# A decoder layer with a mixture of experts: rows fetched by indirect loads, slots inverted by one-hot products, scan projections in other units

### What does this kernel compute?

```python
# B, L, D = 4, 512, 256; T = B*L = 2048 tokens
x1 = layernorm(x + mamba(x))              # selective scan: 512 channels x 16 states
x2 = layernorm(x1 + attention(x1, ctx))   # 16 heads, distance bias, masks
# mixture of experts, E = 8 experts, 2 per token
logits = silu(x2 @ rw1 + rb1) @ rw2 + rb2
_, idx = top_k(logits, 2)
gate = softmax(of the two logits)
y = sum_k gate[k] * (silu(x2 @ we1[idx[k]] + be1[idx[k]]) @ we2[idx[k]] + be2[idx[k]])
out = layernorm(2 * x2 + y)
```

### Which lines change?

The row fetch is turned round. The 32 indirect stores, the fill and the plain loads are gone. x2 is stored to DRAM in token order, batch by batch. The pair held by each slot is computed: with the slot's upper bits (its tile) and lower 7 bits (its row) as one-hots, a product over all pairs, accumulated in PSUM in 32 steps, gives for every row and tile the pair's mark and four times its partition. From these `fetch` (the token's row) and `place_of` (where the result goes) are computed for all 39 tiles, and GpSimd loads each tile's rows by an indirect load, four tiles ahead, behind the indirect store of a tile's results. Apart from that, the projections of the scan stand in other units.

```diff
-        place_of = sb("place_of", [P, 4], U32)
+        fetch = sb("fetch", [P, TILES], U32)
+        place_of = sb("place_of", [P, TILES], U32)
-        xs = place([2, W])
+        xs = place([4, D])
...
-        OUT = range(3, 3 + 2 * TT, 2)
-        Z_AT = (10, 16, 21, 26)
-        SILU_AT = (13, 18, 24, 29)
+        OUT = (2, 5, 8, 10)
+        Z_AT = (13, 18, 24, 29)
+        SILU_AT = (15, 20, 26, 31)
-        MEANS_AT, SCALE_AT, NORM_AT = 13, 18, (20, 21, 23, 26)
-        GATE_AT = (15, 20, 25)
+        MEANS_AT, SCALE_AT, NORM_AT = 13, 18, (21, 23, 24, 28)
+        GATE_AT = (17, 22, 28)
...
+        def store_x2(engine, b):
+            engine.wait_ge(x2_done, TT * (b + 1))
+            engine.dma_start(x2_rows[b * L:(b + 1) * L].rearrange("(p t) d -> p t d", p=P),
+                             x2[:, b * TT:(b + 1) * TT, :]).then_inc(st_x2, 16)
...
-            def load_rows(j, s):
-                sp.dma_start(xs[:, s], row_tile(sorted_x, j)).then_inc(ld_xs[s], 16)
...
+            for k in range(TOP):
+                pe.wait_ge(hot_done, k + 2)
+                pe.wait_ge(marked_done, 2)
+                for n in range(k * NT, (k + 1) * NT):
+                    last = nc.tensor.matmul(bank[7][:, 0:2 * TILES], hot_row[:, n, :], marked[:, n].rearrange("p s j -> p (s j)"),
+                                            start=n == 0, stop=n == TOP * NT - 1)
+            last.then_inc(id_mm, 1)
...
             pe.wait_ge(tile_done, 1)
-            pe.wait_ge(slot_done, 1)
+            pe.wait_ge(fetch_done, 1)
...
+            store_x2(act, B - 1)
             act.wait_ge(route, 12)
             nc.scalar.activation(e2, e2, ACT.Exp).then_inc(e2_done, 1)
+            act.wait_ge(hot_done, 1)
+            nc.scalar.activation(marked[:, :, 1, :], hot_tile, ACT.Identity, scale=four).then_inc(marked_done, 1)
...
-            for k in range(TOP):
-                for side in range(2):
...
-                    for t in range(side * NT // 2, (side + 1) * NT // 2):
-                        nc.gpsimd.indirect_dma_start(sorted_x, bass.IndirectOffsetOnAxis(ap=slot_i[:, k, t:t + 1], axis=0),
-                                                     x2row[:, t, :], None).then_inc(scattered[side], 16)
...
+            nc.gpsimd.tensor_tensor(marked[:, :, 0, :], hot_tile, mark.rearrange("p (n o) -> p n o", o=1).broadcast_to(
+                [P, TOP * NT, TILES]), ALU.mult).then_inc(marked_done, 1)
+
+            def fetch_rows(j):
+                nc.gpsimd.indirect_dma_start(xs[:, j % 4, :], None, x2_rows,
+                                             bass.IndirectOffsetOnAxis(ap=fetch[:, j:j + 1], axis=0)).then_inc(ld_xs[j % 4], 16)
+
+            pool.wait_ge(st_x2, 16 * B)
+            pool.wait_ge(fetch_done, 1)
+            for j in range(4):
+                fetch_rows(j)
+            pool.wait_ge(place_done, 1)
+            for j in range(TILES):
                 pool.wait_ge(y_out, SEED + j + 1)
+                nc.gpsimd.indirect_dma_start(results, bass.IndirectOffsetOnAxis(ap=place_of[:, j:j + 1], axis=0),
+                                             ys[:, j % 2, :], None).then_inc(st_ys[j % 2], 16)
+                if j + 4 < TILES:
+                    pool.wait_ge(xs_mm, SEED + j + 1)
+                    fetch_rows(j + 4)
...
-            nc.vector.tensor_copy(slot_i, slot_f).then_inc(slot_done, 1)
+            chain(nc.vector.tensor_copy(slot_i, slot_f.rearrange("p k t -> p (k t)")))
+            chain(nc.vector.tensor_scalar(slot_hi, slot_i, 7, None, ALU.logical_shift_right))
+            chain(nc.vector.tensor_copy(hi_f, slot_hi))
+            chain(nc.vector.tensor_scalar(slot_lo, slot_i, P - 1, None, ALU.bitwise_and))
+            chain(nc.vector.tensor_copy(lo_f, slot_lo))
+
+            def one_hot(dst, numbers, values, n):
+                width = numbers.shape[-1]
+                return nc.vector.tensor_tensor(
+                    dst, numbers.rearrange("p (o w) -> p o w", o=1).broadcast_to([P, n, width]),
+                    values.rearrange("p (n o) -> p n o", o=1).broadcast_to([P, n, width]), ALU.is_equal)
+
+            dve.wait_ge(lg_mm, SEED + B)
+            one_hot(hot_tile, tile_number, hi_f, TOP * NT).then_inc(hot_done, 1)
+            for k in range(TOP):
+                one_hot(hot_row[:, k * NT:(k + 1) * NT, :], row_number, lo_f[:, k * NT:(k + 1) * NT], NT).then_inc(hot_done, 1)
...
+            dve.wait_ge(id_mm, 1)
+            chain(nc.vector.tensor_copy(mark_i, bank[7][:, 0:TILES]))
+            chain(nc.vector.tensor_scalar(group_i, mark_i, 2, None, ALU.logical_shift_right))
+            chain(nc.vector.tensor_scalar(part_i, mark_i, TT - 1, None, ALU.bitwise_and))
+            chain(nc.vector.tensor_scalar(group_f, group_i, float(L), float(-L), ALU.mult, ALU.add))
+            chain(nc.vector.tensor_tensor(row_id, group_f, bank[7][:, TILES:2 * TILES], ALU.add))
+            chain(nc.vector.tensor_tensor(row_id, row_id, part_i, ALU.add))
+            chain(nc.vector.tensor_scalar(second, row_id, float(T), None, ALU.is_ge))
+            chain(nc.vector.scalar_tensor_tensor(second, second, float(-T), row_id, ALU.mult, ALU.add))
+            nc.vector.tensor_scalar(fetch[:, :], second, 0.0, None, ALU.max).then_inc(fetch_done, 1)
+            chain(nc.vector.scalar_tensor_tensor(spared, row_id, 0.0, spare, ALU.is_lt, ALU.mult))
+            nc.vector.tensor_tensor(place_of[:, :], spared, row_id, ALU.add).then_inc(place_done, 1)
...
-                nc.vector.tensor_copy(place_of[:, r:r + 1], xs[:, s, D:W].bitcast(U32)).then_inc(place_done, 1)
```

More of the change, by code:

```diff
@@ L68 @@
 PAIRS = TT // 2
-FILL = (range(0, (TILES + 1) // 2), range((TILES + 1) // 2, TILES))
 W = D + 1
@@ L99, in route_constants @@
     number = np.tile(np.repeat(np.arange(TILES), E), (P, 1))
-    return np.concatenate([before, go_on, full, number], axis=1).astype(np.float32)
+    row = np.tile(np.arange(P), (P, 1))
+    tile = np.tile(np.arange(TILES), (P, 1))
+    mark = np.tile(np.arange(TOP * NT) + TT, (P, 1))
+    four = TT * np.arange(P)[:, None]
+    spare = TOP * T + np.arange(TILES)[None, :] * P + np.arange(P)[:, None] + L
+    return np.concatenate([before, go_on, full, number, row, tile, mark, four, spare], axis=1).astype(np.float32)
 def tail_rows():
@@ L147, in decoder_kernel @@
         ones_pp = sb("ones_pp", [P, P])
-        sorted_x = nc.dram_tensor("sorted_x", (TILES * P, W), F32).ap()
+        x2_rows = nc.dram_tensor("x2_rows", (T, D), F32).ap()
         b_rows = nc.dram_tensor("b_rows", (B * CHUNKS, CHUNK * L), F32).ap()
@@ L202, in decoder_kernel @@
         mark = at[0]
-        fill = place([len(FILL[0]), W])
+        at[0] += 2 * CHUNK * L
         brow = place([L])
@@ L219, in decoder_kernel @@
         Ball = place([NS, L])
-        assert 2 * CHUNK * L <= len(FILL[0]) * W
         hs = place([RH, QN, L])
@@ L232, in decoder_kernel @@
         at[0] = 0
-        x2row = xx[:, :, :].rearrange("p b (t w) -> p (b t) w", t=TT)
-        x2 = x2row[:, :, 0:D]
+        x2 = xx[:, :, :].rearrange("p b (t w) -> p (b t) w", t=TT)[:, :, 0:D]
         x2T = place([DC, T])
@@ L266, in decoder_kernel @@
         at[0] = 0
-        xs = place([2, W])
+        hot_row = place([TOP * NT, P // 2]).bitcast(BF16)
+        hot_tile = place([TOP * NT, (TILES + 1) // 2]).bitcast(BF16)[:, :, 0:TILES]
+        marked = place([TOP * NT, TILES]).bitcast(BF16).rearrange("p n (s j) -> p n s j", s=2)
+        slot_i, slot_lo, slot_hi = (place([TOP * NT]).bitcast(I32) for _ in range(3))
+        lo_f, hi_f = (place([TOP * NT]) for _ in range(2))
+        assert at[0] <= mark_f
+        at[0] = 0
+        taken = place([TOP, NT, E])
+        upto = place([E, NT])
+        count_of = place([E, NT])
+        at[0] = 4 * D + 2 * DC * P
+        mark_i, group_i, part_i = (place([TILES]).bitcast(I32) for _ in range(3))
+        group_f, row_id, second, spared = (place([TILES]) for _ in range(4))
+        assert at[0] <= TOP * NT * P // 2
+        at[0] = 0
+        xs = place([4, D])
         xsT = place([2, DC, P])
@@ L282, in decoder_kernel @@
         number = place([TILES, E])
-        route_cst = arena[:, at[0] - (P + 2 * E * NT + TILES * E):at[0]]
+        row_number = place([P])
+        tile_number = place([TILES])
+        mark = place([TOP * NT])
+        four = place([1])
+        spare = place([TILES])
+        route_cst = arena[:, at[0] - (P + 2 * E * NT + TILES * E + P + 2 * TILES + TOP * NT + 1):at[0]]
         assert at[0] <= mark_f + TT * L
@@ L288, in decoder_kernel @@
         hot2 = place([NT, E])
-        taken = place([TOP, NT, E])
         m1 = place([NT])
@@ L297, in decoder_kernel @@
         both = place([E, NT])
-        upto = place([E, NT])
         slot = place([E, NT])
-        count_of = place([E, NT])
         tiles_of = place([E])
@@ L307, in decoder_kernel @@
         slot_f = place([TOP, NT])
-        slot_i = place([TOP, NT]).bitcast(U32)
         w1 = place([E, DC * FF])
@@ L357, in decoder_kernel @@
```

(58 more changed lines are left out.)

### What did one profiled run look like?

One profiled execution on the slowest core, in us unless ns is written; L12 is line 12 of the kernel. 1 busy time (PEld: TensorE's weight loads), 2 busy tenths in 40 slices (PEclk: granted clock), 3 DMA queues, 4 the chain that ended last, 5 costly groups with the idle time before them and its releaser, 6 DMA issues.

```text
span 1397.2 us, 17492 instructions
## 1 busy us (share of the span) xinstructions
PE 1118.1 (80%) x5042; PEld 617.6 (44%) x5075; DVE 893.7 (64%) x1414; ACT 682.7 (49%) x1190; POOL 595.5 (43%) x334
## 2 busy tenths in 40 slices
PE   6765177778887878887999999999921999999990
PEld 1221033343343333344333434443611999999980
DVE  4888699999998989976766766764230233222325
ACT  2555456546645744633666556666310443444422
POOL 1112598997987988943405023000045112111112
PEclk8887599998999999998999999999965999999995
DMA  5700110300300200027444344120872111111104
GB/s 172 207 1 1 72 69 1 120 6 11 120 0 15 90 30 15 0 85 232 132 119 152 91 139 147 50 60 16 292 273 90 35 38 34 34 37 38 38 23 184
DMA packets 68964, 114.15 MB, mean 82 GB/s; under 512 B 12170, under 2 KB 48970, under 8 KB 66602
## 3 DMA queue, kind: packets, MB, share of 16 engines
q1 hardware_dynamic: 57530, 98.01, 21.6%
q0 software_dynamic: 3408, 9.33, 1.9%
q10 hardware_dynamic: 7976, 6.21, 1.4%
HBM read 83.99 MB, written 31.71 MB: 83 GB/s over the span
## 4 chain that ended last, share of the span: by engine, by line
PE 49%; POOL 14%; issue 12%; DVE 7%; DMA 3%; ACT 3%; ACTq 1%; POOLq 0%; another core or an unknown queue 0%; DVEq 0%; SPq 0%
PE bank L1019 10%; POOL arena L1352 10%; PE bank L1030 10%; PE bank L845 4%; PE bank L749 4%; PE bank L858 4%; PE bank L833 4%; PE bank L847 3%; POOL sorted_x L1427 2%; DVE arena L1524 2%; PE bank L816 2%; PE bank L800 2%; DVE arena L1566 2%; POOL arena L1345 1%; PE bank L872 1%
## 5 line engine op out<-in xcount | busy, mean ns | idle before, releaser
L1352 POOL TENSOR_TENSOR arena<-arena 128x1024 f32<-128x1024 f32 x128 | 297.2, 2354 | 2.5 <-POOL arena L1345 2.2
L1524 DVE TENSOR_TENSOR_SCAN arena<-bank,arena 128x1024 f32<-128x1024 f32 x128 | 290.6, 2280 | 9.0 <-ACT bank L1139 8.6
L749 PE MATMUL bank<-arena,cst 128*128 128x512 f32 x512 | 250.6, 624 | 2.3 <-DVE arena L1548 1.9
L1139 ACT ACTIVATE bank<-arena 128x511 f32 (+1 forms) x256 | 166.0, 681 | 145.3 <-DVE arena L1524 144.9
L1601 DVE CUSTOM_DVE_ANT_0 arena<-bank,arena 128x512 bf16<-128x512 f32 x256 | 173.0, 689 | 94.3 <-PE bank L833 93.3
L1187 ACT ACTIVATE arena<-bank 128x512 f32<-128x512 f32 x256 | 150.8, 598 | 116.4 <-PE bank L847 85.9
L1282 ACT ACTIVATE arena<-bank,arena 128x128 f32<-128x128 f32 x312 | 89.2, 370 | 178.7 <-PE bank L1019 178.7
L725 PE MATMUL bank<-arena,onehot 96*128 (+1 forms) x256 | 82.7, 406 | 109.8 <-DVE arena L1566 96.6
L1433 POOL DMA_INDIRECT results<-arena,place_of x39 | 53.7, 1377 | 237.7 <-DVE arena L1801 237.7
L749 PEld LDWEIGHTS bank<-arena,cst 128*128 128x128 f32 x512 | 101.4, 200 | 104.7 <-issue 85.5
L1019 PE MATMUL bank<-arena 128*128 128x128 f32 x1248 | 147.0, 276 | 0.1
(11 more groups left out here) (183 smaller groups left out, 1457.2 us busy)
## 6 DMA issues: line engine op xcount, KB each, us to landing
arena<-b_rows SPq DMA_DIRECT2D x16, 1024.0 KB, 4.8
arena<-in_we SPq DMA_DIRECT2D x16, 1024.0 KB, 13.0
arena<-oper SPq DMA_DIRECT2D x31, 448.0 KB, 5.2
oper<-arena SPq DMA_DIRECT2D x84, 128.0 KB, 1.9
arena<-sorted_x SPq DMA_DIRECT2D x39, 128.5 KB
arena<-in_mask SPq DMA_DIRECT2D x4, 1024.0 KB, 6.4
arena<-in_maskT SPq DMA_DIRECT2D x4, 1024.0 KB, 5.6
arena<-results SPq DMA_DIRECT2D x8, 512.0 KB, 6.6
```

The lines of the kernel that those rows point to most:

```text
L749: last = nc.tensor.matmul(ybank, ident, hs[:, u % RH, j, :], start=q == 0 and j == 0, stop=q == NQ - 1 and j == QN - 1)
L1139: last = nc.scalar.activation(dA[:, u % RA, j, 1:], delta[:, c, tok(b, L - 1, 1)], ACT.Exp, scale=A_neg[:, c, n:n + 1])
L1352: nc.gpsimd.tensor_tensor(hs[:, u % RH], dx[:, c % 2:c % 2 + 1, :].broadcast_to([P, QN, L]), Ball[:, q * QN:(q + 1) * QN, :], ALU.mult).th ...
L1524: nc.vector.tensor_tensor_scan(h, banks[:, u % RA * QN * L:(u % RA + 1) * QN * L], h, 0.0, ALU.mult, ALU.add).then_inc(scan_done, 1)
```

### What were the times without the change?

| what | us |
|---|---|
| median of 3 runs | 1397.92 (1396.99 to 1399.13) |
| the profiled execution, its own time | 1398.97 |
| its span in the profile | 1397.2 |
| 0 to 161: TensorE / VectorE / GpSimd busy | 88.65 / 118.37 / 32.85 |
| 161 to 610 (the scan): TensorE / VectorE / GpSimd busy | 353.20 / 415.57 / 395.64 |
| 985 to 1030 (router): TensorE / VectorE / GpSimd busy | 35.64 / 15.70 / 1.45 |
| 1030 to 1076.6 (sorting rows): TensorE / VectorE / GpSimd busy | 0.01 / 3.60 / 32.84 |
| 1076.6 to 1362 (experts): TensorE / VectorE / GpSimd busy | 284.72 / 83.75 / 52.76 |
| one expert tile, TensorE, from 1090.08 to 1097.33 | 7.25 |
| DMA in 985 to 1030, GB/s | 362 |

### Did it help?

| what | before | after |
|---|---|---|
| median, us | 1397.45 (1395.06 to 1399.13, 4 runs) | 1348.39 (1347.23 to 1350.74, 4 runs) |
| span of the profiled execution | 1397.2 | 1346.4 |
| start to the first scan unit on GpSimd | 161.33 | 155.81 |
| scan, first to last product on GpSimd | 447.2 | 430.1 |
| from there to the slots' numbers (attention, router) | 420.6 | 420.0 |

The rows of the table come from instruction times in the two traces. They put the gain of 50.8 us of span at 5.5 us in the start, 17.1 in the scan, 0.6 in attention and router, and 29.5 in the way from the slots to the rows, less 1.9 us in the experts.

The account below looks back on a forecast made before the run. It took the GpSimd-only stretch before the first expert tile, with TensorE and ScalarE idle, as time cut off the end. Sum: 30 (route) + 8 (scan) - 2 (fetch) = 36 us, giving 1362 us, range 1349 to 1378.

Parts of the forecast that it names:

- The route: Between routing and first expert tile: one-hots, short products and indirect loads replace 32 indirect stores; saves about 30 us.
- the last 16 products: End of the products giving the row numbers, between routing and first expert tile; estimated to add 2.5 us.
- GpSimd's scaled copy: Between routing and first tile: GpSimd's and ScalarE's scaled copies hide behind VectorE's one-hots of about 1.5 and twice 2.4 us.
- The scan: Out-projections move to units with no or one state addition; VectorE's waits go in three batches, about 8 us together.
- a few such waits: VectorE's waits of 1.71 and 1.64 us in scan units with up to two state additions; about 8 us together.
- The limit named in the scan: In the scan, the gain is less than 8 us where GpSimd's products, nearly as busy as VectorE, end last.
- The fetch behind the store: In the experts, GpSimd stores tile j, then fetches tile j+4; rows come 6.7 to 8.2 us after tile's end; costs 2 us.

### Why was the prediction wrong: two sizes missed, the route met?

The change made the kernel 49 us faster, and the main cause is the new way from the slots to the tiles' rows: with that part alone the kernel took 28.7 us less than before (1368.91 us against 1397.61). The scan's projections in other units brought 17 us, and the memset that went from the start 3 to 4 us.

- **The route, forecast at 30 us, was right in sum.** The prediction replaced 32 indirect stores, a landing and a load by one-hots, short products and small operations. The traces show 48.75 us before and 19.22 after, 29.5 us less. The row numbers came 12.2 us after the slots, where its terms make 11.9, and that is in part luck, since two errors cancel. The one-hots took 7.95 us together, not 6.3; the last 16 products took 1.22 us, not 2.5, an estimate for which the prediction named no row. It also let GpSimd's scaled copy hide behind the one-hots. The copy took 4.20 us, and the one-hot that began beside it took 4.37 us, where one of the same size had just taken 2.29. From the row numbers to TensorE it then took 6.4 us, not 5.
- **The scan was the step that failed.** The prediction said "a few such waits in each of three batches may go, about 8 us together". Putting all of the scan's places back cost 17 us. It took two visible waits of VectorE on TensorE, of 1.7 and 1.6 us, for the whole price, and it took the count of state additions in a unit for the reason. The main reason was the empty unit before: TensorE idled 3.68 us in unit 2, its granted clock then was 0.50 (from 395.61 to 400.05 us, in the third batch), the lower of its two levels of 1.2 and 2.4 GHz, and the four additions of unit 3 took 3.62 us in place of 1.88. With the output projections back in their old units the kernel took 1362.46 us, and with the first of them computed once more in the empty unit 1350.15: more work, and 12.3 us faster, 9.1 of them in the scan by the traces (433.3 us against 442.4). The filler doesn't give all of it back, as the changed kernel's scan took 430.1 us; what the last 3.2 us are isn't known. The trace of the kernel before has two further slow stretches in its third batch, from 427.2 and 456.9 us on, at clocks of 0.70 and 0.69, both behind waits of TensorE of about 2 us; no run tests these by themselves. The Trainium skill, TensorE: Matmul & The Clock Gate, section "What's actually happening", says that the clock is throttled by default and that activity releases it; the traces agree, with 0.50 behind the idle and 1.00 with the filler.
- **The limit named in the scan was the wrong engine.** The prediction let GpSimd's products cap the gain. GpSimd was busy 99.3 us in the third batch before and after; VectorE comes nearest to the batch's length now, busy 105.3 of 108.65 us.
- **The start was left out.** The prediction put nothing on what stands ahead of the scan, though the diff takes a memset of 128x5140 off GpSimd. In the trace it runs for 4.38 us, and VectorE's operation of 512 elements beside it took 3.35 us in place of 0.54. ScalarE then waited for VectorE's rows (1.51, 2.20 and 2.19 us, in place of 0.43 and 2.19), and TensorE for ScalarE, and TensorE's granted clock was 0.70 in place of 0.90 from 19 to 36 us. The scan began 5.5 us later than in the changed kernel. The changed kernel with only that memset put back starts its scan 6.0 us later and takes 3.1 us more. What of this delay is due to the clock was not measured apart. The Trainium skill, SBUF — State Buffer, section "SBUF: two separate sides", says that VectorE in its two-port modes and GpSimd hold one shared pair of ports in turn, each for a whole instruction; the trace agrees as far as it goes: VectorE's operation ended 0.28 us after the memset did, while no row shows in which mode it ran.
- **The fetch behind the store, forecast to cost 2 us, was right in size by luck and wrong in cause.** The prediction had the rows come 6.7 to 8.2 us after a tile's end, with TensorE asking after 7.25. Its terms (1.5, a store of 1.87, a fetch of 1 to 1.9, a landing of 2.65) make 7.0 to 7.9, and they count the fetch twice: the 2.65 us run from the start of the last store itself (1071.51 us), so its time on GpSimd lies inside them. The rows come after 5.9 us, and no tile waits: GpSimd's store and fetch took 0.99 and 1.56 us in the step shown, and a fetch lands 3.5 us after its start. The experts lost 1.9 us all the same. More than half of it is in the first tile's products, 6.17 us in place of 5.00, which ran at a granted clock of 0.50 for 5.0 us in place of 2.5.

The sum by stage is 5.5 + 17.1 + 0.6 + 29.5 - 1.9 = 50.8 us of span against a forecast of 36 (49.1 us by the medians). With the scan and the start at their measured sizes the forecast would have come out at 36 + 9 + 5.5 = 50.5 us. So the miss lies in these two terms, the scan's at 8 in place of 17 and the start's at nothing.

### What carries over to other kernels?

Read TensorE's row ahead of a slow unit, not only the unit. Here products that took twice their usual time stood behind an idle of 3.68 us, and moving work into that idle took it off the loaded unit and sped up the products that stayed. When a diff deletes an operation on GpSimd, look at what VectorE did beside it; an operation that seems off the chain may hold the chain through the other engine, as the memset did at the start. The change put such a pair in anew, GpSimd's scaled copy beside the third one-hot. And where per-row indirect DMAs stand alone on the chain, computing the inverse list by one-hot products was worth the extra arithmetic here: 19.2 us against 48.75.

### What did the runs show that was not expected?

- Products that nobody reads made the kernel 12.3 us faster. In the scan they are worth 9.1 us, with TensorE's granted clock at 1.00 over the next unit.
- A memset on GpSimd stretched one VectorE operation from 0.54 to 3.35 us, and the scan began 3.6 to 6.0 us later in the kernels that have it.
- The part from attention to the slots, nearly the same instructions in all kernels, took between 402.3 and 406.5 us in the profiles. The granted clock is a large part of it: in the changed kernel it was 0.50 from 801.5 to 804.9 us and 0.51 from 968.7 to 972.1, with TensorE busy throughout. In the second stretch eight products took 4.83 us in place of 3.70. With the memset put back the clock was 1.00 from 641 to 998 us, and the part was 3.7 us shorter. Why the clock fell in the one and not in the other isn't known. Differences of that size between kernels should be read from the stage that was changed, not from the whole time alone.
